# Text unit's du rotated by half the rows, stages reordered, and D spreads ahead of U in the last units

## What was changed

The text unit's du is written in two halves of 64 rows, each into the other half's rows, so that the spread of U reads rows turned by 64; the first spread waits for the first half alone. In the text unit the order of work changes on four engines: TensorE (gate, transposed norm, scores, convolution of unit 1, B and C rows, fewer clock matmuls), ScalarE (sessions, raw delta, B, C and gate copies among the decays), VectorE (norm steps between a score product and a scan, unit 1's delta earlier) and GpSimd (which norm steps its C products wait for). In units 4 and 5, three places issue both D spreads ahead of both U spreads, GpSimd's wait for the last norm comes one pair earlier, and turn, weight rows and the projection of unit 4 come sooner. Parts of the diff that add or delete only empty lines are left out.

```diff
...
         delta_done, du_done = sem("delta_done"), sem("du_done")
+        first_half_done = sem("text_du_first_half_done")
         b_copied, c_copied, c_mm = sem("b_copied"), sem("c_copied"), sem("c_multiplied")
...
+        def turn_of(u):
+            return P // 2 if u == 0 else 0
...
-        NORM_BEHIND = {1: LN_OPS + 7, 2: 2 * LN_OPS, 5: 2 * LN_OPS + 7, 6: 3 * LN_OPS}
+        NORM_AHEAD = {1: LN_OPS + 7, 6: 2 * LN_OPS + 7, 7: 3 * LN_OPS}
         DL_BANK, DU_BANK, Y_BANK, SIDE = 0, 4, bank[6], bank[7]
...
                         k = 2 * j + i
-                        o = 32 * (k % NSTRIP) + 8 * (k // NSTRIP)
+                        o = (32 * (k % NSTRIP) + 8 * (k // NSTRIP) + turn_of(u)) % P
                         sp.dma_start(u_drive[:, slot, i, :],
...
                     pool.wait_ge(ret_mm, 2 * NI)
-                if J in NORM_BEHIND:
-                    pool.wait_ge(ln, NORM_BEHIND[J])
-                if u == NU - 2 and j == 6:
+                    pool.wait_ge(du_done, 2)
+                if J in NORM_AHEAD:
+                    pool.wait_ge(ln, NORM_AHEAD[J])
+                if u == NU - 2 and j == 5:
                     pool.wait_ge(n3, 8)
...
                 pool.wait_ge(b_copied, u + 1)
+                if u == 0 and slot == 0:
+                    pool.wait_ge(ln, 2 * LN_OPS)
                 o = u_drive[:, slot, :, :]
...
                         half_c_product(u, j)
-                    if u == 1 and j == 0:
+                    if u == 0 and j == 5:
                         g_.memset(xl_t[:, :], 1.0).then_inc(ones_row, 1)
...
             decays(0)
-            c_copy(0)
-            decays(1)
...
+            c_copy(0)
+            decays(1)
             retained(0)
             decays(2)
+            z_copy(0)
             root(0)
             decays(3)
-            z_copy(0)
+            normed(0)
             decays(4)
-            normed(0)
-            z_copy(1)
-            decays(5)
-            retained(1)
-            decays(6)
             session(1)
             raw(1)
+            decays(5)
             softplus(1)
+            b_copy(1)
+            decays(6)
+            retained(1)
+            c_copy(1)
+            decays(7)
+            z_copy(1)
+            decays(8)
             root(1)
-            b_copy(1)
-            decays(7)
-            decays(8)
-            c_copy(1)
             normed(1)
...
                         root3(1)
+                    if u == 1 and j == 1:
+                        session(2)
                     if pair(u, j) + 2 < NU * PAIRS:
...
                         late = 1 if u == 1 else 0
-                        if j == late:
+                        if j == 0 and u > 1:
                             session(u + 1)
...
                         z_copy(u + 2)
-                    if u == NU - 1 and j == 1:
+                    if u == NU - 1 and j == 0:
                         turned(0)
-                    if u == NU - 1 and j == 2:
                         weight_row(0)
...
                 if c == 1:
-                    pe.wait_ge(c_copied, 2)
+                    pe.wait_ge(z_copied, 2)
                 for q in range(TC):
...
                     pe.wait_ge(prelu, 1)
+                if u == 1:
+                    pe.wait_ge(prep_v, 7)
+                    pe.wait_ge(c_copied, 2)
                 at_least(pe, added, u - 2)
...
                     pe.wait_ge(prep_v, 1)
-                else:
+                if u == 1:
+                    pe.wait_ge(prep_v, 7)
+                if u > 1:
                     pe.wait_ge(z_copied, u + 1)
...
-            def spread(o, J, i, data):
+            def spread(o, J, i, data, turned=0):
                 k = 2 * (J % PAIRS) + i
-                rows = slice(32 * strip(J, i), 32 * strip(J, i) + 32)
+                first = (32 * strip(J, i) + turned) % P
+                rows = slice(first, first + 32)
                 kk = k // NSTRIP
...
                 u = J // PAIRS
-                pe.wait_ge(du_done, u + 1)
+                if J == 0:
+                    pe.wait_ge(first_half_done, 1)
+                else:
+                    pe.wait_ge(du_done, u + 1)
                 at_least(pe, drive_done, own(J))
...
                     pe.wait_ge(sc_mixed, J + FIRST_MIXED)
-                spread(bank[DU_BANK + i], J, i, du[:, u % 2, :]).then_inc(du_mm, 1)
+                spread(bank[DU_BANK + i], J, i, du[:, u % 2, :], turn_of(u)).then_inc(du_mm, 1)
...
                 spread_du(0, i)
-            c_rows(0)
+            retain(1)
...
             score(3)
-            retain(1)
+            c_rows(0)
             spreads(1, 1)
...
             mixer_out(0)
-            keep_clock(3)
-            keep_clock(3)
...
             retain(4)
+            conv_z(0)
+            keep_clock(3)
             spreads(3, 3)
-            conv_z(0)
-            keep_clock(4)
+            turn(0)
+            retain(5)
+            score(6)
             for i in range(2):
                 spread_delta(4, i)
-            score(6)
-            turn(0)
-            retain(5)
-            pe.wait_ge(prep_v, 7)
+            conv_x(1, SIDE)
+            score(7)
+            raw_delta(1)
+            spreads(5, 5)
+            retain(6)
+            pe.wait_ge(pick_done, 5)
+            b_rows(1)
+            spreads(6, 6)
+            retain(7)
+            c_rows(1)
+            mixer_out(1)
+            spreads(7, 8)
+            for i in range(2):
+                spread_delta(8, i)
             conv_z(1)
-            score(7)
-            retain(6)
-            spreads(5, 5)
-            retain(7)
-            spreads(6, 6)
-            mixer_out(1)
-            conv_x(1, SIDE)
             skip(0)
-            raw_delta(1)
             for J in range(4):
                 sums(J)
-            pe.wait_ge(pick_done, 5)
-            b_rows(1)
-            for i in range(2):
-                spread_delta(7, i)
-            spreads(8, 8)
-            c_rows(1)
...
                 u, j = divmod(J, PAIRS)
+                if (u, j) == (NU - 1, 1):
+                    weight_rows(0)
                 if J + 2 < END:
...
                         keep_clock(J + 2)
-                    for i in range(2):
-                        spread_delta(J + 2, i)
-                        if J + 3 < END and not by_pool(J + 3):
+                    if (u, j) in ((NU - 2, 6), (NU - 1, 0), (NU - 1, 4)):
+                        for i in range(2):
+                            spread_delta(J + 2, i)
+                        for i in range(2):
                             spread_du(J + 3, i)
+                    else:
+                        for i in range(2):
+                            spread_delta(J + 2, i)
+                            if J + 3 < END and not by_pool(J + 3):
+                                spread_du(J + 3, i)
                 if j == (2 if u == 1 else 1):
...
                 if u == NU - 1:
+                    if j == 0:
+                        turn3(0)
                     if j == 1:
-                        turn3(0)
-                    if j == 2:
-                        weight_rows(0)
-                    if j == 3:
                         project(u - 1)
...
                 dve.wait_ge(silu_done, u + 1)
-                v.tensor_tensor(du[:, u % 2, :], delta[:, u % 2, :], xc[:, d, cols(c)], ALU.mult).then_inc(du_done, 1)
+                if turn_of(u):
+                    for half, signal in ((0, first_half_done), (1, du_done)):
+                        rows, to = slice(DM * half, DM * half + DM), slice(DM - DM * half, P - DM * half)
+                        v.tensor_tensor(du[to, u % 2, :], delta[rows, u % 2, :], xc[rows, d, cols(c)], ALU.mult)\
+                            .then_inc(signal, 1)
+                else:
+                    v.tensor_tensor(du[:, u % 2, :], delta[:, u % 2, :], xc[:, d, cols(c)], ALU.mult).then_inc(du_done, 1)
...
             norm_0, norm_1 = norm(0), norm(1)
-            products(0)
-            for J in range(MIXING):
+            def scans_and_mix(J):
                 scans(J, (0,))
                 mix(FIRST_MIXED + J)
+                if J == 2:
+                    steps_of(norm_0, 5)
                 scans(J, (1,))
-                if not by_pool(J + 1):
-                    products(J + 1)
-                if J == 1:
-                    prelus(0)
-                    steps_of(norm_0, 7)
-                if J == 2:
-                    steps_of(norm_0, 7)
+            products(0)
+            scans_and_mix(0)
+            products(1)
+            scans_and_mix(1)
+            products(2)
+            prelus(0)
+            steps_of(norm_0, 7)
+            scans_and_mix(2)
+            products(3)
+            steps_of(norm_0, 2)
+            scans_and_mix(3)
+            scans_and_mix(4)
+            products(5)
             scans(5)
+            finish_delta(1)
+            delta_x(1)
             products(6)
+            scans(6)
+            products(8)
```

(6 more changed lines are left out.)

## The computation

```python
def tok(x, G):                                   # retention mixer, T = 1024, D = 64
    q, k, v = x @ Wq + bq, x @ Wk + bk, x @ Wv + bv
    y = ((G * (q @ k.T)) @ v) @ Wo + bo
    return where(y >= 0, y, prelu_a * y)

def mamba(x):                                    # 128 inner rows, 16 states, 4 taps, rank 4
    xh, z = split(rmsnorm(x) @ in_proj.T)
    xc = silu(conv(xh) + conv_b)
    dt, B, C = split(xc @ x_proj.T)
    delta = softplus(dt @ dt_w.T + dt_b)
    h_t = exp(delta * A) * h_{t-1} + delta * B * xc
    return ((h_t . C) + xc * D) * silu(z) @ out_proj.T + x

h = concat(tok(x, G), txt)                       # 1024 + 512 tokens, 64 wide
h = h + mamba_fw(layernorm(h)) + flip(mamba_bw(flip(layernorm(h))))
h = h + ffn_on_the_tokens_above_the_median_weight(layernorm(h))
```

## The kernel as it stood

| | |
|---|---|
| time, median of 3 runs | 270.04 us (268.93 to 278.64) |
| profiled execution's own time | 269.07 us |
| its span, slowest core (7) | 267.3 us (cores 261.1 to 267.3) |
| TensorE matmul busy | 238.7 us, 89% |
| VectorE busy | 226.1 us, 85% |
| GpSimd busy | 155.1 us, 58% |
| ScalarE busy | 129.9 us, 49% |
| granted TensorE clock, 22 to 50 us and 50 to 77 us | 0.84 and 0.85 |
| granted TensorE clock, 128 to 158 us | 1.00 |

### Profiler output for the unedited kernel

One profiled execution on the slowest core, in us unless ns is written; L12 is line 12 of the kernel. 1 busy time (PEld: TensorE's weight loads), 2 busy tenths in 40 slices (PEclk: granted clock), 3 DMA queues, 4 the chain that ended last, 5 costly groups with the idle time before them and its releaser, 6 DMA issues.

```text
span 267.3 us, 3275 instructions; the slowest of 8 cores (261.1 to 267.3 us)
## 1 busy us (share of the span) xinstructions
PE 238.7 (89%) x981; PEld 88.6 (33%) x981; DVE 226.1 (85%) x322; ACT 129.9 (49%) x211; POOL 155.1 (58%) x85
## 2 busy tenths in 40 slices
PE   7999997999999959999999999999929994988790
PEld 3532232334433312333433333333312342333450
DVE  3667659677979939799999999999999997899994
ACT  1494121143594287548944794479411352131840
POOL 3300303357227967998999899989953791481101
PEclk9999769599799998999999999999986998699996
DMA  7696442000004430144214421443041000000002
GB/s 195 215 359 163 49 60 29 0 0 2 1 8 48 57 44 2 21 49 58 34 16 48 57 38 13 49 58 42 11 48 20 0 2 1 0 0 2 0 1 59
DMA packets 7448, 12.43 MB, mean 47 GB/s; under 512 B 1956, under 2 KB 2212, under 8 KB 7432
## 3 DMA queue, kind: packets, MB, share of 16 engines
q1 hardware_dynamic: 6992, 11.24, 25.1%
q10 hardware_dynamic: 440, 1.00, 1.2%
HBM read 6.07 MB, written 0.39 MB: 24 GB/s over the span
## 4 chain that ended last, share of the span: by engine, by line
PE 59%; DVE 13%; issue 4%; ACT 4%; DVEq 0%
PE psum L644 58%; DVE states L1256 3%; ACT psum L513 1%; DVE states L1124 1%; DVE states L1251 1%; DVE stat L1220 1%; DVE x_mid L1221 0%; DVE gamma L1161 0%; DVE x_sq L1225 0%; DVE y_gate L1170 0%; DVE x_sq L1222 0%; DVE stat L1219 0%; DVE stat L1223 0%; ACT L470 0%; ACT L477 0%
## 5 line engine op out<-in xcount | busy, mean ns | idle before, releaser
L513 ACT ACTIVATE psum<-psum,a_neg 128x512 f32<-128x512 f32 x96 | 60.4, 661 | 74.2 <-PE psum L644 74.1
L644 PE MATMUL psum<-delta,pick 32*128 32x512 f32 x192 | 71.7, 653 | 0.0
L644 PE MATMUL psum<-du,pick 32*128 32x512 f32 x148 | 54.1, 658 | 11.4 <-DVE states L1124 9.2
L361 POOL TENSOR_TENSOR front<-gamma,c_all 128x1024 f32<-128x1024 f32 x24 | 56.3, 2354 | 12.0 <-DVE gamma L1161 9.3
L361 POOL TENSOR_TENSOR front<-states,c_all 128x1024 f32<-128x1024 f32 x19 | 44.6, 2356 | 30.0 <-DVE x_mid L1230 7.0
L1124 DVE TENSOR_TENSOR states<-psum,b_all 128x1024 f32<-128x1024 f32 x37 | 44.8, 1210 | 8.3 <-PE psum L644 4.2
L1161 DVE TENSOR_TENSOR_SCAN states<-psum,states 128x512 f32<-128x512 f32 x38 | 46.1, 1250 | 0.7 <-ACT psum L513 0.6
L644 PEld LDWEIGHTS psum<-delta,pick 32*128 32x128 f32 x192 | 21.7, 189 | 34.4 <-issue 31.6
L361 POOL TENSOR_TENSOR gamma<-states,c_all 128x1024 f32<-128x1024 f32 x4 | 9.4, 2348 | 37.6 <-DVE states L1161 21.0
L1161 DVE TENSOR_TENSOR_SCAN gamma<-psum,gamma,states 128x512 f32<-128x512 f32 x24 | 29.2, 1266 | 0.1
L644 PE MATMUL psum<-zeros 128*128 128x512 f32 x52 | 28.5, 650 | 0.0
(11 more groups left out here) (138 smaller groups left out, 286.0 us busy)
## 6 DMA issues: line engine op xcount, KB each, us to landing
u_drive<-du SPq DMA_DIRECT2D x22, 256.0 KB
gamma<-in_gamma_t SPq DMA_DIRECT2D x8, 512.0 KB, 7.4
ssm_weights<-in_pack_ssm ACTq DMA_DIRECT2D x1, 708.0 KB, 7.5
front<-in_first SPq DMA_DIRECT2D x1, 504.0 KB, 4.9
ffn_weights<-in_pack_ffn SPq DMA_DIRECT2D x1, 360.0 KB, 11.3
out<-x_rms SPq DMA_DIRECT2D x1, 256.0 KB, 2.7
mix_weights<-in_pack_mix ACTq DMA_DIRECT2D x1, 128.5 KB, 6.7
resid<-in_txt ACTq DMA_DIRECT2D x1, 128.0 KB, 5.0
```

Of the source, the lines that this page charges most:

```text
L361: g_.tensor_tensor(y_part(J), h[d][:, 2 * j:2 * j + 2, :], c_all[:, u % 2, :].rearrange("p (o t) -> p o t", o=1).to_broadcast([P, 2, CH]), ...
L513: a.activation(o[:, :], o[:, :], ACT.Exp, scale=a_neg[:, n:n + 1]).then_inc(decay_done, 1)
L644: return t_.matmul(o, lhsT, rhs, start=start, stop=stop, **kw)
```

## Expected

VectorE was taken to bound the kernel where the change acts; 6 + 1.5 + 2 - 0.7 + 2.7 = 11.5 us, counted as 9 us, gave 270.0 - 9 = 261.0 us, range 256.5 to 266.5.

## On the chip

Change in run time: -3.3%.

The changed kernel takes 260.86 us (median of 4 runs, 259.09 to 261.5) against 269.93 us for the kernel before; the ratio is 0.9665, 95% interval 0.9600 to 0.9731: 9.07 us, faster. The ratio leaves out runs in the chip's slower state, such as the one of 278.64 us of the kernel before. In the profiled executions the slowest core's span falls from 267.3 to 257.3 us and the median core's from 264.4 to 255.8 us.

A forecast was written before the change was run, and what follows sets the result against it.

The forecast's parts named there:

- VectorE's idle time in the text unit: Text unit, 22 to 98 us: VectorE bounds the kernel there and stands idle 18.6 us, which can be won.
- Half of the waits for score and drive products: Text unit: turned du wins half of 3.9 us, reordered scores and norm steps about half of 8.3 us; together 6 us.
- Two of the gate's 4.1 us: Text unit: ScalarE's second session starts before a pair of decays, which then queue behind it; wins 2 of 4.1 us.
- The softplus, 1.5 us: Text unit: the softplus moves to where scans cover it, winning 1.5 us of VectorE's 2.3 us wait.
- the second half of du, 0.7 us against: Text unit: writing du in two halves costs about 0.7 us for the second half.
- 2.7 us in units 4 and 5: Units 4 and 5: shorter 1.73 us step and two waits of 1.1 us removed; together 2.7 of 3.7 us won.
- The discount from 11.5 to 9 us: Whole kernel: waits removed in one place often return in the next, so 9 us counted of the 11.5 us sum.
- The slower side: Text unit: both sessions hold scans 4.1 us each, reordering wins nothing, 3.7 us won at end: 274.5 us; over 2% slower 0.04.

## Afterwards

### Why the prediction was right in its sum and wrong in one term

In this section D is the spread of delta, which ScalarE turns into the decays, U is the spread of du, which VectorE's drive products read, and a scan needs both.

**Main cause.** The 9.1 us come from the text unit, the first of the six units, on VectorE's chain of scans: the median core's stretch from its first drive product to the first scan after the first gate fell from 71.2 to 62.4 us, 8.8 us, while the stretch of units 4 and 5, the last two, grew from 45.7 to 46.4 us. With the changes in units 4 and 5 undone the kernel took 259.72 us, no slower than the 260.86 us of the whole change.

**What in the text unit paid.** Three parts were undone one at a time in the changed kernel. The order of TensorE's and VectorE's work among the score products: 264.71 us, 3.9 us lost. The rotation: 263.58 us, 2.7 us lost. The place of ScalarE's second silu session: 262.85 us, 2.0 us lost. These add up to 8.6 of the 9.1 us; each is uncertain by one to two. The rotation alone in the kernel before gained 3.8 us (265.74 us against 269.50 us), so the new order without it is worth about 6 us and the rotation 2.7 to 3.8 us.

**Point by point.**

- *That VectorE's idle time in the text unit is what can be won.* Right. Its waits from 20 to 102 us fell from 18.6 to 7.0 us, and the scans of the middle units followed at the old pace (95.2 us before, 94.7 us after).
- *Half of the waits for score and drive products, 6 us for rotation and order together.* Right in kind, and low: undone one at a time, order and rotation cost 3.9 and 2.7 us, 6.6 us in all, and on the slowest core these waits fell from 12.2 to 2.4 us. The rotation works as forecast: with it undone the waits ahead of the products of pairs 1, 2 and 5 were 1.20, 1.20 and about 1.2 us, with it they are 0.46, 0.46 and 0.45 us. One mechanism was missed. The prediction put the score products' waits on scores standing behind gate and clock matmuls. For the first of them it was the matmul that still read the buffer that the product was to overwrite (the mixer's "retained product", score products times v). In the kernel before, TensorE ran the score and then that retained product, and VectorE's score product began just after the latter ended, at 26.52 + 1.08 = 27.60 us:

```profile
25.46 1.13 PE L644 MATMUL psum<-front 64*128 64x512 f32 x4 [0.60 <-DVE states L1124]
26.52 1.08 PE L644 MATMUL psum<-front,v_all 128*64 128x512 f32 x4
...
27.77 1.22 DVE L1053 TENSOR_TENSOR front<-gamma,psum 128x1024 f32<-128x1024 f32 x1 [1.31 <-PE psum L644]
```

  In the changed kernel the retained product stands ahead of the score, in time in which TensorE would wait anyway, and the score product follows the score (26.13 + 1.13 = 27.26 us):

```profile
23.95 1.08 PE L654 MATMUL psum<-front,v_all 128*64 128x512 f32 x4
26.13 1.13 PE L654 MATMUL psum<-front 64*128 64x512 f32 x4 [1.10 <-DVE states L1144]
...
27.30 1.22 DVE L1073 TENSOR_TENSOR front<-gamma,psum 128x1024 f32<-128x1024 f32 x1 [0.17 <-PE psum L654]
```

- *Two of the gate's 4.1 us, because the decays then queue behind ScalarE's session.* Right in size: with the session put back behind the decays of pair 11 2.0 us were lost, and in the changed kernel the gate no longer waits but the next scan waits 2.67 us for its decays (1.56 us on five of the eight cores). The reason holds in part: of the 2.67 us the session makes 1.2, from the end of TensorE's D at 85.98 us to the start of the decays at 87.20 us, and the D itself, which came late, the rest.
- *The softplus, 1.5 us, and the second half of du, 0.7 us against.* No run changes either alone. The wait for unit 1's softplus, 1.76 us, is gone from the trace, but in the kernel before only three cores had it (0, 5 and 7, with a clock of 0.85 to 0.88 from 50 to 77 us). The second half of du costs 0.7 us of VectorE's time (1.40 us for 0.69 us), and nearly all of it comes back at once, because the first drive product no longer waits 0.63 us for its U: from the delta before du to that product 3.30 us pass where 3.18 us did.
- *2.7 us in units 4 and 5.* Wrong; this is the step that failed. It took three waits of VectorE for time that could be won, and put at nothing the way to the scans' decays over TensorE. Every row that it named did change: the scalar step fell from 1.73 to 0.17 us and the waits before the addition and the root, 1.1 us each, vanished. But two new waits for decays came, on all eight cores: 1.73 us before the scans of pair 43 (the fourth pair of the last unit; no wait before), and 2.70 to 2.87 us before the last scans, those of pair 47 (0.59 us before on the slowest core). Without the matmuls on zeros that stand ahead of D at these two pairs to hold TensorE's clock, five in all, the kernel took 256.34 us, 4.5 us less, and both waits were gone.

  At pair 43 the change made the wait itself. The matmuls on zeros stood there before as well, and D followed in time:

```profile
211.17 1.98 PE L644 MATMUL psum<-zeros 128*128 128x512 f32 x4
213.08 1.13 PE L644 MATMUL psum<-delta,pick 32*128 32x512 f32 x4
```

  In the changed kernel the weight rows of the feed-forward, moved ahead, come first, with their wait for ScalarE; with units 4 and 5 put back as they were this wait was gone too:

```profile
200.43 1.13 PE L654 MATMUL psum<-mix_weights,stat 128*128 128x128 f32 x8 [0.96 <-ACT front L558]
201.39 1.88 PE L654 MATMUL psum<-zeros 128*128 128x512 f32 x4
203.21 1.13 PE L654 MATMUL psum<-delta,pick 32*128 32x512 f32 x4
```

  At pair 47 TensorE spreads U, sums, runs three matmuls on zeros, and only then spreads the D that the last decays need. This way already ended last in the kernel before, with 0.59 us of wait. The 1.10 us that VectorE saved at the root went into that wait, and the zeros took 4.42 us in the changed kernel where they had taken 3.12 us, as this row of the kernel before shows:

```profile
231.51 3.12 PE L644 MATMUL psum<-zeros 128*128 128x512 f32 x6
```

- *The discount from 11.5 to 9 us.* It was argued from waits that return elsewhere, which is what happened in units 4 and 5; but its size was a guess. It matches the tail's 2.7 us that were not won, so the sum came out near the measured 9.07 us; without the tail the terms of the text unit make 6 + 1.5 + 2 - 0.7 = 8.8 us, where the median core shows 8.8 us. The agreement of the total is luck in part: the counted tail and the discount are of the same size.
- *The slower side, sessions that hold the scans and an order that wins nothing.* The decays of pair 11 were held, 1.2 us by the session, less than the 4.1 us that the gate had waited; no scan waited for those of pair 5; and the order won.

**The clock.** Part of the slowest core's gain goes with TensorE's clock; this is read from cores that differ in it, not from a run that changes it alone. In the kernel before, the cores did not run alike: core 7, then core 4, view of windows (busy us of each engine, then granted clock, DMA share, GB/s):

```profile
22.00:50.00 28.00, 25.35 (x75) 7.64 (x74) 18.87 (x24) 6.82 (x12) 6.99 (x3) 0.84 0.36 54
50.00:77.00 27.00, 26.63 (x87) 9.88 (x88) 21.10 (x31) 13.01 (x21) 11.71 (x5) 0.85 0.00 1
...
22.00:50.00 28.00, 24.86 (x78) 8.38 (x74) 21.42 (x32) 7.32 (x13) 7.17 (x4) 0.94 0.40 65
50.00:77.00 27.00, 26.18 (x104) 9.55 (x102) 23.72 (x34) 15.84 (x25) 13.92 (x6) 1.00 0.07 9
```

The text stretch took 74.4 us on core 7 and 69.1 us on core 4; in the changed kernel it takes 61.5 to 63.7 us on all cores, with 0.94 to 1.00 from 22 to 50 us and 0.87 to 0.94 from 50 to 77 us. So on a core that kept its clock, as core 4 did, the same text stretch fell by 7.5 us (to 61.5 us), and on core 7 by 11.0 us (to 63.3 us). The prediction read its waits on core 7: there VectorE's waits from 20 to 102 us were 18.6 us, on core 4 13.6 us. The changed kernel does not need the rotation for its clock: with it undone the cores had 0.88 to 1.00 from 22 to 50 us. In the kernel before, the rotation alone went with 0.88 to 1.00 there, against 0.83 to 0.95 without it. With the old order of the mixer stretch the low clock is back (0.85 to 0.94); why the one order keeps it is not settled.

### What to carry to other kernels

When two small matmuls that are issued side by side read the same rows of the array, move one operand to other rows: here that took 0.7 us from each of three waits of the consumer. Before a wait on an engine is counted as a gain, follow the chain past it: in units 4 and 5 three waits of VectorE were removed, and TensorE's queue, with clock matmuls on zeros and other work moved ahead in front of the work that mattered, took all of it back. And where a double buffer is rewritten, look for the last reader of the buffer as well as for the producer of the new data.

### What the hardware showed that was not expected

- Matmuls on zeros that keep the clock can cost more than the clock is worth: five of them removed ahead of two pairs of the last unit won 4.5 us, though the last D then ran at the lower level (2.08 us and not 1.13 us for its four passes).
- The length of TensorE's waits alone did not decide its clock. On core 7 of the kernel before, TensorE's matmuls doubled in time at about 31 us (1.97 us for a retained product that takes 1.08 us) after waits of 0.60 and 0.49 us; in the changed kernel waits of 1.10, 0.57 and 0.55 us at the same place left them at full speed.
- VectorE's scalar steps can end with a GpSimd instruction that was under way. In the kernel before, the 1.73 us step on 128 x 4 elements ended at 195.75 us, and GpSimd's C product ran from 193.36 to 195.72 us. The Trainium skill's "SBUF — State Buffer", in "SBUF: two separate sides", describes a port pair that GpSimd and some kinds of VectorE's instructions hold one at a time, for a whole instruction; these rows agree with it, and in the changed kernel, where GpSimd is held back one pair earlier for these steps, the step took 0.17 us.
